# Sums of the exponentiated k taken by the context products, and k and q signalled ahead of v, in four token layers

## The diff under test

Behind each pair of v's tiles stand two columns of ones, so the context products have 130 columns, and their last two hold the sums of the exponentials of k in PSUM. VectorE no longer sums k; it takes the reciprocals from PSUM, of group 0 alone and of groups 1 to 3 together, each ahead of the context copies of those groups. TensorE signals after q (`s_kq`) and again after v (`s_v`).

```diff
+VW = P + 2
...
-        vs = sb("vs", [P, NX])
+        vs = sb("vs", [P, TILES // 2 * VW])
+        vt = vs[:, :].rearrange("p (n e) -> p n e", e=VW)
...
-                    nc.scalar.copy(part(vs, g), bank(g, 1)).then_inc(s_vs, 1)
+                    act.wait_ge(s_v, l * G + g + 1)
+                    nc.scalar.copy(vt[:, GP * g:GP * (g + 1), 0:P], bank(g, 1).rearrange("p (t e) -> p t e", e=P)).then_inc(s_vs, 1)
...
+            nc.vector.memset(vt[:, :, P:VW], 1.0).then_inc(s_ones, 1)
...
-                    dve.wait_ge(s_kqv, l * G + g + n)
+                    dve.wait_ge(s_kq, l * G + g + n)
...
                 for g in (0, 2):
-                    dve.wait_ge(s_ke, l * G + g + 2)
-                    ksum, krec = kst[:, 1, GT * g:GT * (g + 2)], kst[:, 2, GT * g:GT * (g + 2)]
-                    link(nc.vector.reduce_sum(ksum, ke[:, GW * g:GW * (g + 2)].rearrange("p (i n) -> p i n", n=S), X_AXIS))
-                    nc.vector.reciprocal(krec, ksum).then_inc(s_krec, 2)
                     dve.wait_ge(s_qe, l * G + g + 2)
...
-                for g in range(G):
-                    dve.wait_ge(s_ctx, l * G + g + 1)
-                    dve.wait_ge(s_krec, l * G + g + 1)
-                    for t in range(GP):
-                        for b in range(2):
-                            i = GT * g + 2 * t + b
-                            last = nc.vector.scalar_tensor_tensor(out=cx[:, P * i:P * (i + 1)], in0=bank(g, b, P * t, P),
-                                                                  scalar=kst[:, 2, i:i + 1], in1=own, op0=ALU.mult, op1=ALU.mult)
-                    last.then_inc(s_cx, 1)
+                def context(g, b, t):
+                    return bank(g, b, VW * t, P)
+
+                for first_g, n in ((0, 1), (1, 3)):
+                    for g in range(first_g, first_g + n):
+                        dve.wait_ge(s_ctx, l * G + g + 1)
+                    sums = ps[:, 1024 * first_g:1024 * (first_g + n)].rearrange("p (g b n) -> p g b n", g=n, b=2)[:, :, :, P:P + VW + 1:VW]
+                    krec = kst[:, 2, GT * first_g:GT * (first_g + n)].rearrange("p (g t b) -> p g b t", g=n, b=2)
+                    link(nc.vector.reciprocal(krec, sums))
+                    for g in range(first_g, first_g + n):
+                        for t in range(GP):
+                            for b in range(2):
+                                i = GT * g + 2 * t + b
+                                last = nc.vector.scalar_tensor_tensor(out=cx[:, P * i:P * (i + 1)], in0=context(g, b, t),
+                                                                      scalar=kst[:, 2, i:i + 1], in1=own, op0=ALU.mult, op1=ALU.mult)
+                        last.then_inc(s_cx, 1)
...
-                    for i in range(2):
+                    for i, done in enumerate((s_kq, s_v)):
                         for t in range(GP):
                             last = nc.tensor.matmul(bank(g, i, GW * (1 - i))[:, P * t:P * (t + 1)], h[:, P * t:P * (t + 1)],
                                                     w[:, W_QV + P * i:W_QV + P * (i + 1)], start=True, stop=True)
-                    last.then_inc(s_kqv, 1)
+                        last.then_inc(done, 1)
...
+                pe.wait_ge(s_ones, 1)
                 for g in range(G):
                     pe.wait_ge(s_kqT, l * G + g + 1)
                     pe.wait_ge(s_vs, l * G + g + 1)
                     for t in range(GP):
                         for b in range(2):
                             rows = slice(S * b, S * (b + 1))
-                            last = nc.tensor.matmul(bank(g, b, P * t, P), kqT[rows, g, 0, P * t:P * (t + 1)],
-                                                    part(vs, g)[rows, P * t:P * (t + 1)], start=True, stop=True,
+                            last = nc.tensor.matmul(bank(g, b, VW * t, VW), kqT[rows, g, 0, P * t:P * (t + 1)],
+                                                    vt[rows, GP * g + t, :], start=True, stop=True,
                                                     tile_position=(S * b, 0))
                     last.then_inc(s_ctx, 1)
```

More of the change, by code:

```diff
@@ L1095, in token_kernel @@
         s_h = sem("s_h")
-        s_kqv = sem("s_kqv")
+        s_kq = sem("s_kq")
         s_ks = sem("s_ks")
@@ L1100, in token_kernel @@
         s_qe = sem("s_qe")
+        s_v = sem("s_v")
         s_vs = sem("s_vs")
-        s_krec = sem("s_krec")
+        s_ones = sem("s_ones")
         s_qn = sem("s_qn")
```

## The program it belongs to

```python
def _linear_attn(x, Wq, Wk, Wv, Wo, bo):
    b, n, dm = x.shape
    split = lambda t: t.reshape(b, n, HEADS, DH).transpose(0, 2, 1, 3)
    scale = DH ** (-0.25)
    q = jax.nn.softmax(split(x @ Wq) * scale, axis=-1)
    k = jax.nn.softmax(split(x @ Wk) * scale, axis=-2)
    v = split(x @ Wv)
    context = jnp.einsum('bhnd,bhne->bhde', k, v)
    out = jnp.einsum('bhnd,bhde->bhne', q, context)
    out = out.transpose(0, 2, 1, 3).reshape(b, n, dm)
    return out @ Wo + bo
```

## Baseline

| | |
|---|---|
| Time, median of 3 runs | 787.23 us (784.05 to 787.71) |
| The profiled execution: its time | 777.94 us |
| Its span, first to last instruction | 776.1 us |
| PE busy | 634.0 us (82%) |
| DVE busy | 553.7 us (71%) |
| ACT busy | 359.8 us (46%) |
| Mean granted TensorE clock | 0.949 |

### Profiler output for the unedited kernel

One profiled execution on the slowest core, in us unless ns is written; L12 is line 12 of the kernel. 1 busy time (PEld: TensorE's weight loads), 2 busy tenths in 40 slices (PEclk: granted clock), 3 DMA queues, 4 the chain that ended last, 5 costly groups with the idle time before them and its releaser, 6 DMA issues. The chain is left out here.

```text
span 776.1 us, 22391 instructions
## 1 busy us (share of the span) xinstructions
PE 634.0 (82%) x10251; PEld 422.1 (54%) x10251; DVE 553.7 (71%) x791; ACT 359.8 (46%) x485; POOL 49.6 (6%) x88
## 2 busy tenths in 40 slices
PE   3799964677799737667999299999988999898997
PEld 2777742334577513336767133345467878787754
DVE  7858987996588869975798778835227675757462
ACT  0025459700155579000546498645124747474762
POOL 4000000002000000010000000010010202020200
PEclk9999995999999959999999699999989999999999
DMA  8101100004011000040120000131040000000001
GB/s 325 25 22 43 43 2 1 1 2 144 9 58 43 3 0 2 1 144 3 43 63 3 1 2 2 42 104 30 3 153 0 3 1 1 1 2 1 1 1 29
DMA packets 11694, 26.30 MB, mean 34 GB/s; under 512 B 3408, under 2 KB 4176, under 8 KB 11600
## 3 DMA queue, kind: packets, MB, share of 16 engines
q1 hardware_dynamic: 11312, 24.21, 9.4%
q10 hardware_dynamic: 288, 0.66, 0.2%
HBM read 24.34 MB, written 0.52 MB: 32 GB/s over the span
## 5 line engine op out<-in xcount | busy, mean ns | idle before, releaser
L459 ACT ACTIVATE V<-ps,wts 128x1024 f32<-128x1024 f32 x96 | 101.8, 1111 | 233.0 <-PE ps L812 233.0
L633 DVE BATCH_NORM_STATS2 stats<-V 128x6 f32<-128x512 f32 x192 | 117.9, 676 | 16.3 <-ACT V L459 16.2
L509 DVE STREAM_TRANSPOSE room<-V 128x2048 f32<-128x2048 f32 x48 | 107.2, 2273 | 6.7 <-ACT V L408 6.7
L705 PE MATMUL ps<-room,tab 128*128 128x384 f32 x192 | 74.0, 524 | 30.6 <-DVE room L516 30.6
L408 ACT ACTIVATE V<-V,small 128x2048 f32<-128x2048 f32 x48 | 96.7, 2081 | 3.8 <-DVE small L660 3.8
L693 PE MATMUL ps<-room,tab 32*32 32x512 f32 x1536 | 67.6, 649 | 24.0 <-DVE room L509 24.0
L705 PEld LDWEIGHTS ps<-room,tab 128*128 128x128 f32 x192 | 35.5, 198 | 79.7 <-DVE room L516 56.8
L812 PEld LDWEIGHTS ps<-tab,room 64*128 64x128 f32 x1024 | 59.6, 188 | 29.2 <-issue 25.2
L516 DVE STREAM_TRANSPOSE room<-ps 128x1024 f32<-128x1024 f32 x48 | 56.7, 1220 | 20.3 <-PE ps L693 20.3
L627 DVE STREAM_TRANSPOSE room<-ps 128x2048 f32<-128x2048 f32 x24 | 55.5, 2315 | 19.5 <-PE ps L755 19.4
L812 PE MATMUL ps<-tab,room 64*128 64x128 f32 x1024 | 65.8, 278 | 1.8 <-DVE room L627 1.8
(11 more groups left out here) (227 smaller groups left out, 913.3 us busy)
## 6 DMA issues: line engine op xcount, KB each, us to landing
room<-in_modes SPq DMA_DIRECT2D x28, 384.0 KB, 5.8
r_ky<-in_modes SPq DMA_DIRECT2D x20, 384.0 KB, 3.0
wl<-in_layers SPq DMA_DIRECT2D x3, 452.0 KB, 5.9
wm<-in_mixture SPq DMA_DIRECT2D x1, 874.5 KB, 8.4
tab<-in_table SPq DMA_DIRECT2D x1, 656.5 KB, 4.7
room<-in_turned SPq DMA_DIRECT2D x1, 512.0 KB, 3.7
V<-in_pixels SPq DMA_DIRECT2D x4, 128.0 KB
out_dram<-ke SPq DMA_DIRECT2D x4, 128.0 KB, 2.5
```

Source lines behind the costliest of these rows:

```text
L459: nc.scalar.activation(Vm[:, 2 * h:2 * h + 2, r, 512 * q:512 * (q + 1)], bank(half_of_u(q, r) + 2 * h, 2).rearrange("p (m n) -> p m n", m= ...
L509: nc.vector.transpose(T[n % 3].rearrange("p (k n) -> p k n", k=16), Vk[:, :, P * n:P * (n + 1)]).then_inc(s_T, 1)
L633: last = nc.vector.bn_stats(stats[:, 16 * q + 4 * r + m, :], Vm[:, m, r, 512 * q:512 * (q + 1)])
L705: last = nc.tensor.matmul(bank(4 + (2 * (u % 2) if l < L - 1 else 0) + pair)[:, 0:MODES * CH], fwd_x[layout][ri], y[:, :, MODES * ri:MODES ...
```

## Expected

Bound: each token layer's attention chain of waits through VectorE, with fillers limiting TensorE's gain. 1.45 us gained less 0.7 us handover gives about 0.75 us a layer, 3 us in all: 784.2 us, range 780.3 to 788.0 us.

## Measured

Faster: a run takes 0.78% less time than it did.

The changed kernel was faster by 0.8%: the ratio to the kernel before is 0.9922, with a 95% interval of 0.9898 to 0.9947. The ratio leaves out executions far above a kernel's shortest: over all 22 of each the medians are as good as equal, 784.57 us against 784.87 us, as the changed kernel's times spread wider, from 774.04 to 800.9 us against 780.67 to 793.83 us.

A forecast was written before the change was run, and what follows sets the result against it.

The forecast's parts named there:

- The chain that the forecast named: Attention part, each token layer: VectorE from last k, q, v products to last normalised q, TensorE's transposes and contexts, masked copies.
- one term of its sum: TensorE's gain at the last q transposes in each token layer, put at 1.45 us earlier, limited by the filler products.
- VectorE's part: Two sums of k with reciprocals save 1.8 us a layer, the earlier signal 0.5; last normalised q some 2.3 us earlier.
- The step that failed: Last q transposes on TensorE, behind the fillers: start at about 593.2 instead of 594.67 us, 1.45 us earlier.
- The handover: Between context products and copies: two reciprocals, 0.29 us each, plus some 0.15 us wait; copies end about 0.7 us later.
- Two more columns: Context products, widened by two columns each: claimed to cost nothing.
- The other side: Output products: idle TensorE's clock falls, some 4 us longer in one or two layers, about 792 us; slower: chance 0.06.

## Review

### Why the prediction was right in its direction and wrong in its size

The forecast was 3 us less, 0.4%. Measured were 0.8% less (0.53 to 1.02%). The chain that the forecast named is the one that became shorter; one term of its sum was too small.

**The main cause.** At the full clock each token layer is 1.17 us shorter, measured from its first k product to the end of its output products (20.75 to 19.58 us). Over four layers that is 4.7 us, or 0.6% of 784.87 us, inside the measured interval; the forecast had 0.75 us a layer. In the execution whose clock held in all four layers the stretch from the first k product to the end was 6.0 us shorter than in the profiled execution before; the 1.3 us beyond the 4.7 belong mostly to lower clocks in the first two layers before, which the forecast did not count and which may be chance. Both parts of the change take their share: with k and q signalled ahead of v, and nothing else changed, the outputs were done 0.45 us earlier, with the columns of ones alone 0.72 us earlier, and the two add up to the 1.17. The ones set but read by no product moved nothing (20.75 us).

**VectorE's part was sized right.** Taking away two sums of k with their reciprocals and signalling k and q ahead of v was to make the last normalised q ready 2.3 us earlier; it started 2.17 us earlier (13.43 to 11.26 us).

**The step that failed: what TensorE would take of it.** The forecast put the last q transposes 1.45 us earlier, held by the filler products (matmuls whose results nobody reads, between the transposes). They came 1.79 us earlier, and the context products behind them 1.85 us; 1.85 less the 0.68 given back below is the 1.17. The fillers do hold them: with one filler less the transposes came another 0.38 us earlier. But the sum had laid the fillers' busy times end to end with the transposes. In the trace a group of matmuls begins before the shown end of the group ahead of it: the first q transposes began at 675.73 us, where the two fillers ahead of them show 674.87 + 1.03 = 675.90, and the last ones at 677.90, where the four fillers show 676.17 + 1.89 = 678.06. These two overlaps make 0.33 us of the 0.34 us that were missed at the transposes. The Trainium skill, in "TensorE: Matmul & The Clock Gate", section "Back-to-back issue gap", says that in a stream of weight loads and matmuls the spacing follows from both, pipelined; this trace agrees as to the pipelining, with 0.16 and 0.17 us of overlap, but does not show what sets the spacing.

**The handover was sized right, in time.** Ahead of its context copies VectorE now takes two reciprocals from PSUM and waits for the last context product. This handover was to cost 0.7 us; from context products to outputs done it is 6.66 us instead of 5.98, so 0.68. Two more columns cost nothing: the 32 context products take 2.06 us both ways.

**The other side came true in part.** The forecast named, as the way to a slower time, that VectorE's wait would leave TensorE idle and that its clock would then fall in the output products, at some 4 us a layer, and gave all slower outcomes together 0.06. That is what happens, in some executions and some layers: behind a wait of 0.39 us between the output products of the first and the second group the clock fell from 2.4 to 1.2 GHz and the fourth layer lost 3.1 us in one execution, while in another it lost nothing. That such falls are why the median over all executions did not move (784.57 against 784.87 us), although the layers at the full clock are shorter, is argued and not shown: in the execution with that fall most of the longer time lay in the tower ahead of the token layers, which took 10 us more than before with the same code. The handover alone, put into the kernel before, made it 1.2% slower, and the clock fell behind the wait in three of the four layers traced; a filler of 248 columns in that wait of the changed kernel left the layer's length as it was and brought the median over all executions to 780.27 us, 0.7% below that of the kernel before beside it (785.74).

**What stays open.** The filler both ends the wait and adds work, so the runs don't tell which of the two keeps the clock up. Nor do they tell why the fall comes in some layers only: in 13 of 24 with the same wait there was none. The clock also fell elsewhere in the token layers, in the kernel before too (0.50 from 629.4 to 632.8 us, in the second layer, ahead of its context products). The tower's mean clock over its 570 us varied between traces, from 0.90 to 0.94, with the same code, and the first k product behind it came at 579.39 to 593.00 us; the runs don't show why, nor how much of the spread over all executions is the tower's.

### What to carry to other kernels

A sum over the rows of a matmul's operand can ride as columns of ones in a product that is made anyway: two columns more cost nothing here, and two VectorE sums left the chain. But look at what the new order leaves TensorE to wait for: a handover of 0.7 us on another engine can cost several times that (3.1 and 6.5 us in two layers here) if TensorE's clock falls behind it, and only several executions, with their granted clocks, show it. And when groups of pipelined matmuls are added up, use the distances between their starts, not their busy times.

### What the runs showed of the hardware

Behind a single wait of 0.38 to 0.51 us, between output products that otherwise follow one another, the granted clock fell from 2.4 to 1.2 GHz in 11 of 24 layers, for several microseconds and at a cost of 3.1 us in one measured case and 6.5 us in another. Kernels in which the same products ran without that wait showed no fall at them in 16 layers. The Trainium skill, in "TensorE: Matmul & The Clock Gate", section "A second HAM failure mode: psum-queue depth-cycling", tells of a kernel whose frequent micro-idles between groups of matmuls let the clock swing between full and half rate; the traces here agree that a short idle can be followed by half rate (0.50), though here it is one wait among the output products of a layer.
